# Eight chunk loads instead of one for the first activation tile of a linear-attention layer

## What was changed

For the first tile only, the load of x (2048 KB) is split into 8 loads of one chunk (256 KB) each, on the same queue and the same semaphore. The cast to bfloat16 of chunk c waits for load c and not for the whole tile. The other tiles are loaded as before.

```diff
             xw = bufs["x"].write_waits()
-            tx = em.dma("sync", lambda e, t=t: e.dma_start(
-                out=x_sb.ap().rearrange("p (c s) -> p c s", s=T),
-                in_=xT.rearrange("(c p) (t s) -> p t c s", p=128, s=T)[:, t, :, :]),
-                xw, "dX")
+            if t == 0:
+                xtk = []
+                for c in range(NCK):
+                    xtk.append(em.dma("sync", lambda e, c=c: e.dma_start(
+                        out=x_sb.ap().rearrange("p (c s) -> p c s", s=T)[:, c, :],
+                        in_=xT.rearrange("(c p) (t s) -> p t c s",
+                                         p=128, s=T)[:, 0, c, :]),
+                        xw if c == 0 else [], "dX"))
+                tx = xtk[-1]
+            else:
+                tx = em.dma("sync", lambda e, t=t: e.dma_start(
+                    out=x_sb.ap().rearrange("p (c s) -> p c s", s=T),
+                    in_=xT.rearrange("(c p) (t s) -> p t c s",
+                                     p=128, s=T)[:, t, :, :]),
+                    xw, "dX")
+                xtk = [tx] * NCK
             bufs["x"].wrote(tx)
 
-            ap_toks = ln_full(xf, [tx] * NCK, lnv, bufs["ln"].write_waits())
+            ap_toks = ln_full(xf, xtk, lnv, bufs["ln"].write_waits())
```

## The computation

```python
x = x + attn(layernorm(x))        # x: (8, 4096, 1024)
x = x + ffn(layernorm(x))

def attn(y):                      # 16 heads of 64
    q = relu(heads(y @ Wq + bq)); k = relu(heads(y @ Wk + bk))
    v = heads(y @ Wv + bv);       u = y @ Wu + bu
    kv = abs_clamp(einsum('bhnd,bhne->bhde', k, v))   # sums over all tokens
    out = layernorm(merge(einsum('bhnd,bhde->bhne', q, kv))) * ln_w + ln_b
    return (u * out) @ Wo + bo

def ffn(y):                       # hidden 4096; a low-rank term is added in h and out
    return gelu(y @ W1.T + b1 + ...) @ W2.T + b2 + ...
```

## Where the time went without the edit

| | before |
|---|---|
| two timed runs | 2649.47 and 2758.94 us (median 2704.2) |
| the profiled execution's own time | 2646.9 us |
| its span, slowest core (all: 2611.3 to 2645.4) | 2645.4 us |
| TensorE matmul busy | 2039.2 us, 77% |
| VectorE / ScalarE busy | 705.1 us, 27% / 606.5 us, 23% |
| GpSimd's DMA queue (software) | 74.46 MB, 13.9% of 16 engines' span |
| the hardware DMA queue | 179.47 MB, 18.8% |

### Profiler output for the unedited kernel

One profiled execution on the slowest core, in us unless ns is written; L12 is line 12 of the kernel. 1 busy time (PEld: TensorE's weight loads), 2 busy tenths in 40 slices (PEclk: granted clock), 3 DMA queues, 4 the chain that ended last, 5 costly groups with the idle time before them and its releaser, 6 DMA issues.

```text
span 2645.4 us, 20440 instructions; the slowest of 8 cores (2611.3 to 2645.4 us)
## 1 busy us (share of the span) xinstructions
PE 2039.2 (77%) x7807; PEld 768.8 (29%) x7960; DVE 705.1 (27%) x1159; ACT 606.5 (23%) x901; POOL 68.1 (3%) x121
## 2 busy tenths in 40 slices
PE   4741777877644867786986997897897898699797
PEld 0210222222211212332432442342342343243243
DVE  2310333333254444124015004104203202401500
ACT  2201222222320101033222313303313313322230
POOL 0000000000000000000000000000000000000000
PEclk9775777777765767897997998898798799799798
DMA  8999111110210365421430440340341242143033
GB/s 159 130 139 115 48 48 48 48 48 16 80 40 0 113 169 143 155 96 48 161 126 32 149 153 32 127 153 23 111 180 43 80 160 95 48 162 125 1 128 127
DMA packets 53364, 255.25 MB, mean 96 GB/s; under 512 B 5009, under 2 KB 5137, under 8 KB 33297
## 3 DMA queue, kind: packets, MB, share of 16 engines
q1 hardware_dynamic: 35138, 179.47, 18.8%
q0 software_dynamic: 18128, 74.46, 13.9%
HBM read 239.23 MB, written 58.72 MB: 113 GB/s over the span
## 4 chain that ended last, share of the span: by engine, by line
PE 46%; DVE 12%; ACT 7%; DMA 6%; issue 2%; DVEq 0%; ACTq 0%; SPq 0%; POOL 0%; POOLq 0%
PE psum L951 17%; PE psum L863 16%; PE psum L602 5%; PE psum L514 4%; DMA stage<-w2c 3%; DMA w2f<-stage 2%; ACT sq_sb L215 2%; DVE ln_sh L275 2%; ACT t_sb L582 2%; DVE q_sh L585 2%; DVE t_sb L273 1%; DVE t_sb L579 1%; ACT xb_sh L544 1%; DVE t_sb L576 1%; PE psum L222 1%
## 5 line engine op out<-in xcount | busy, mean ns | idle before, releaser
L863 PE MATMUL psum<-ln_sh,w1blk 128*128 128x512 bf16 x1998 | 492.6, 403 | 56.9 <-DVE ln_sh L275 51.2
L951 PE MATMUL psum<-h_sb,w2blk 128*128 128x512 bf16 x2007 | 442.7, 380 | 13.6 <-ACT h_sb L880 6.5
L863 PEld LDWEIGHTS psum<-ln_sh,w1blk 128*128 128x128 bf16 x2048 | 205.0, 102 | 344.3 <-DVE ln_sh L275 82.7
L978 DVE SCALAR_TENSOR_TENSOR outc<-psum,cstf,x_sb 128x512 f32<-128x512 f32 x64 | 48.1, 751 | 907.8 <-PE psum L951 792.5
L951 PEld LDWEIGHTS psum<-h_sb,w2blk 128*128 128x128 bf16 x2048 | 200.2, 98 | 256.0 <-issue 12.0
L880 ACT ACTIVATE h_sb<-psum,cstf 128x512 bf16<-128x512 f32 x256 | 175.9, 687 | 395.8 <-PE psum L863 234.1
L218 PE MATMUL psum<-xb_sh,ones_c 128*1 128x512 bf16 x192 | 97.1, 506 | 134.5 <-ACT xb_sh L288 130.7
L373 PE MATMUL psum<-wk_sb,ln_sh 128*128 128x512 bf16 x495 | 153.9, 437 | 57.6 <-DVE ln_sh L275 56.5
L602 PE MATMUL psum<-q_sh,wo_sb 128*128 128x512 bf16 x504 | 127.2, 413 | 61.6 <-DVE q_sh L585 60.8
L521 ACT ACTIVATE q_sh<-psum,cstf 128x512 bf16<-128x512 f32 x64 | 44.0, 687 | 506.0 <-PE psum L514 505.9
L215 ACT ACTIVATE sq_sb<-xb_sh 128x512 bf16<-128x512 bf16 x192 | 120.8, 629 | 80.3 <-PE psum L222 69.3
(11 more groups left out here) (103 smaller groups left out, 1270.1 us busy)
## 6 DMA issues: line engine op xcount, KB each, us to landing
w1blk<-w1f SPq DMA_DIRECT2D x56, 1024.0 KB, 5.0
w2blk<-w2f SPq DMA_DIRECT2D x56, 1024.0 KB, 4.9
x_sb<-xT SPq DMA_DIRECT2D x9, 2048.0 KB, 10.0
outT<-outc POOLq DMA_DIRECT2D x64, 256.0 KB, 2.3
x_sb<-xT POOLq DMA_DIRECT2D x7, 2048.0 KB, 8.1
lnx<-ln_sh SPq DMA_DIRECT2D x8, 1024.0 KB, 5.0
w1c<-w1tb POOLq DMA_DIRECT2D x1, 8192.0 KB, 82.9
w2c<-w2tb POOLq DMA_DIRECT2D x1, 8192.0 KB, 80.5
```

Source lines behind the costliest of these rows:

```text
L863: lambda e, js=js, k=k, b=b, wbuf=wbuf, t=t: e.matmul(bank(b), w1blk[:, wbuf * 4096 + k * 512 + js * 128: wbuf * 4096 + k * 512 + (js + 1) ...
L951: lambda e, jsub=jsub, c=c, jc=jc, wbuf=wbuf, t=t: e.matmul(bank(c), w2blk[:, wbuf * 4096 + jsub * 1024 + c * 128: wbuf * 4096 + jsub * 10 ...
```

## On the chip

About level: a run takes 0.47% more time than it did.

Over 25 executions the changed kernel has a median of 2654.86 us, over 24 executions beside it the kernel before has 2642.47 us. The ratio after to before is 1.0047, 95% interval 1.0033 to 1.006: 0.47% slower, about 12 us. (In some executions one die ran at a lower clock and the time was up to 8% longer; the medians count these, the ratios leave them out, and the high one of the two first times of before, 2758.94 us, was such a one.)

The account below looks back on a forecast made before the run. The prediction took the kernel to be bound by DMA where the change acts; the lower timed run of 2649.5 us plus 6 gave 2655 us, expected between 2634 and 2685 us, with 0.96 for within 2%.

Parts of the forecast that it names:

- the path: Eight loads landing in turn make the first tile late; feed-forward casts holding the third x load let little reach the end.
- the chunk's landing: Time for one 256 KB chunk load of the first tile to land: 4.5 to 7 us expected.
- the first tile's lateness: End of the first tile's statistics: 2 to 22 us later, about 10 in the likeliest case.
- the chain: First tile's eight loads share one semaphore, so each starts only when the one before has landed: 24 us becomes eight of about 3.
- the early casts: First tile's eight casts of x start as chunks land, which could hide up to about 9 of 11.4 us.
- the base: The time the forecast started from: the lower timed run of the kernel before, 2649.5 us.
- the added term: What the forecast added to the whole kernel's time for the change: plus 6 us.
- The sum: Whole kernel: the lower timed run of 2649.5 us plus 6, giving 2655 us.
- the prediction's own sum: End of the first tile's statistics: 3.6 + 8 x 4.2 + 2 = 39 us, as before, if landings came every 4.2 us.
- the cap: Third x load lands late until the feed-forward casts end, then quickly: cost capped near 13 to 17 us, 0.6%.
- an earlier issue would be kept one for one: Third x load: an earlier issue would land earlier, so a gain would be kept; 9 us saved if chunks land every 3 us.

## Review

### Why the prediction was off: the path was right, the chunk's landing and with it the first tile's lateness were put too low

**The main cause.** The eight chunk loads share one semaphore, and the helper makes each wait until the one before has landed. On the slowest core these waits came to 51.9 us over seven loads, and the mean first tile was stored 26.2 us later than before. With the same eight loads on eight semaphores the first tile was 6.9 us earlier than before and the kernel took 2631.71 us, about 17 us less than before in the same batch: ratio 0.9934 (0.9913 to 0.9956) instead of 1.0047. That one edit separates the slower kernel from a faster one.

**What held.** The prediction saw the chain, said that chunks landing more than 4.2 us apart would make the first tile late, and that the early casts could hide up to 9 us. Both are borne out: on the slowest core the chunks came 7.5 us apart, and with every cast of x put behind the last chunk the first tile was another 7.6 us later. It also said that the casts of the two feed-forward weights, from DRAM to DRAM on GpSimd's queue, would keep most of the lateness from the end. In the profiled executions they kept about half: the load of the third tile was issued 26.7 us late, and 12.7 us came through at that tile, 12.3 at the end. 2655 us was forecast and 2654.86 measured, but that agreement is luck: the base was 7 us too high and the added term 6 us too low.

**The step that failed.** The sum began from a single time, 2649.5 us, and added 6. The median of before is 2642.47 us, and what was added is 12. The term that failed is the first tile's lateness, "2 to 22 us later, about 10 in the likeliest case"; it was 26.2. Ten us later means a chunk every 5.4 us. The landing was put at 4.5 to 7 us, and the median of the slowest core, 6.3, lies in that. But there eight chunks took 60 us from the first issue to the last cast (3.7 to 63.9), 7.5 us each: some landings took up to 11.5 us, and such a chain adds up its mean, not its median. With 7.5 us the prediction's own sum (3.6 + 8 x 7.5 + 2) ends the statistics at 65.6 us; they ended at 65.9. So the mechanism was right and the size of the landing was not. The one row that measured a small load beside the casts (8.7 us for the load of cstr) was nearer to 7.5 than the value used. The Trainium skill ("DMA: Bandwidth & Descriptors", section "Anatomy of one DMA") gives, for DMAs that GpSimd issues, a fit of about 2.0 us fixed plus the bytes at 436 GB/s, an estimate of 2.6 us for 256 KB. The chunks here were issued on the sync queue beside another queue's casts; over the 8 cores they landed after 2.7 to 12.0 us, 7.3 in the mean, and the measurement decides. The same section of the Trainium skill also says that the wait for a semaphore stands on the issuing sequencer; the trace agrees, with 51.9 us on the sync queue.

**Where half of it went.** The prediction capped the cost at 13 to 17 us, and 12.7 was measured at the third tile. Even when the casts of x waited for the last chunk and the load of the third tile was issued 82 us later than before, the third tile was only 16.4 us later in the profiled execution, so the cap held there. What was wrong is that an earlier issue would be kept one for one: with eight semaphores that load was issued 6.3 us earlier, and the third tile was stored 20.2 us earlier in the profiled execution. Most of this load does not move when it is issued. Beside a cast it gets at most about one packet of 2 KB for each of 32 KB, and it goes through in the pause between the two casts: 781 packets in 10 us against 14 in a slice 40 us later. With that pause closed, by a semaphore of its own for the second cast, most of the load went through only after both casts and the third tile was stored 17 us later. With the casts moved behind all loads of the first pass over the eight tiles, the whole 24 us of the chained chunks reached the end, and unchained chunks gained 7 us on the slowest core instead of 17. Round-robin between queues packet by packet is what the Trainium skill states ("DMA: Bandwidth & Descriptors", section "Queues, rings and completion order"); the counts here, 31 against 32 packets, agree.

**What stays open.** Part of the 12.7 of 26.7 us can be followed in the traces (means of 8 cores). The third load was issued 26.7 us later, but its first packet moved only 6.2 us later (182.5 against 176.3 us): in the kernel before that was 52 us after its issue, and the store of the second tile, ahead of it in the same queue, moved until 170 us. The second cast's first packet moved 3.7 us later (190.0 against 186.3 us), and from there to the load's last packet it took 64.2 instead of 54.0 us. With eight semaphores the second cast began 3.7 us earlier and that last stretch took 37.5 us. So most of the lateness, and most of the gain, is made in what is left of the load when the pause ends. Why that is more or less was not settled: how many packets each of the 16 engines has left is not in the traces, and the cores of one execution scatter widely. That these casts do it is shown; the exact share is not.

### What to carry to other kernels

Splitting a load paid here only when the pieces could be in flight together: look whether a helper puts every DMA of a semaphore behind the one before, and give each piece that is waited for its own semaphore. A chain of n small loads costs n times the mean landing beside the traffic that is there, so take that price from a small load in the same stretch of the trace. Before a delay is carried to the end, look for the next transfer that is held up by something else, since that one sets how much of it, or of a gain, gets through.

### What was not expected of the hardware

A load of 2 MB that took about 10 us alone took 109.5 to 128.8 us beside a DRAM-to-DRAM cast on another queue. In the mean of the kernel before its first packet came 52 us after the issue, behind a store in its own queue that moved until 170 us; the two queues alternate by packet (31 packets against 32 in 10 us), and the cast's packets hold 32 KB, the store's 8 KB and the load's 2 KB.

Moving those casts behind the first pass ended that pass 82.7 us earlier (533.7 against 616.4 us in the mean) but the kernel only by 1.5% (ratio 0.9854), about 39 us. Most of the rest is lost where the second pass begins. On all 8 cores its first load went out 0.65 us after the second cast had landed, in the mean 59 us after the last matmul of the first pass, where before it followed that matmul after 11.5 us. The code gives that load no wait for the cast; what holds it is not shown, but the sync queue's wait there is at the end of the program's first block, in which the cast was issued.
